# A gather-and-sum kernel for a graph network: gathers waited for in rows of nine, twelve one-hot buffers, sums ten batches later

**Trace summary.** How to read it: one execution, slowest core, us unless ns; L and a number is a source line. 1 busy time by engine, 2 the same in 40 slices (tenths; PEclk the granted TensorE clock), 3 DMA queues, 4 the chain that set the end, 5 groups by cost and what they waited for, 6 DMA issues and landing times. The chain is left out here.

```text
span 8270.5 us, 218958 instructions
## 1 busy us (share of the span) xinstructions
PE 6640.5 (80%) x59496; PEld 5658.8 (68%) x59895; DVE 6166.9 (75%) x20052; ACT 3275.4 (40%) x9071; POOL 4361.9 (53%) x5518
## 2 busy tenths in 40 slices
PE   5955577699788888888876988885988884997887
PEld 4855567666466666666675777774987774997775
DVE  7999888733477777777776777776877767887776
ACT  4743333344333333333334540003650005668995
POOL 0000366600277777777733557773657761666771
PEclk8975799899877777778788999998999996999996
DMA  0000466511244444444445877776887763887773
GB/s 24 2 2 1 106 153 151 128 37 37 58 106 107 106 106 105 107 106 106 106 128 187 287 263 208 208 201 170 338 314 204 208 191 120 333 338 216 208 208 118
DMA packets 640402, 1262.20 MB, mean 153 GB/s; under 512 B 121108, under 2 KB 179132, under 8 KB 639896
## 3 DMA queue, kind: packets, MB, share of 16 engines
q1 hardware_dynamic: 418919, 704.46, 25.8%
q0 software_dynamic: 199040, 544.46, 24.2%
q10 hardware_dynamic: 22196, 10.20, 0.4%
HBM read 780.96 MB, written 477.75 MB: 152 GB/s over the span
## 5 line engine op out<-in xcount | busy, mean ns | idle before, releaser
L1214 POOL DMA_INDIRECT GS<-t1d,KI x1564 | 1486.4, 950 | 547.8 <-issue 527.3
L1106 PE MATMUL PS<-w,GS 128*128 128x128 f32 x6128 | 795.2, 283 | 173.6 <-DVE AREA L1048 62.8
L1106 PE MATMUL PS<-w,AREA 128*128 128x128 f32 x6048 | 808.6, 283 | 156.9 <-DVE w L1005 62.3
L1106 PEld LDWEIGHTS PS<-w,GS 128*128 128x128 f32 x6128 | 728.6, 193 | 240.6 <-DVE w L1005 161.7
L1005 DVE TENSOR_TENSOR w<-PS,KI 128x512 f32<-128x512 f32 x964 | 666.4, 691 | 301.4 <-issue 282.7
L1106 PEld LDWEIGHTS PS<-w,AREA 128*128 128x128 f32 x6048 | 721.6, 191 | 244.0 <-DVE w L1005 138.7
L2549 PE MATMUL PS<-AREA 128*128 128x128 bf16 x13392 | 840.9, 219 | 23.0 <-ACT GS L2475 5.2
L2549 PEld LDWEIGHTS PS<-AREA 128*128 128x128 bf16 x13392 | 790.3, 98 | 78.7 <-issue 5.7
L2524 DVE TENSOR_SCALAR AREA<-PS,w 128x1024 bf16<-128x1024 bf16 x558 | 715.9, 1284 | 159.0 <-DMA w<-dend 81.4
L2493 POOL TENSOR_TENSOR AREA<-AREA,w 128x192 int32<-128x192 int32 x1116 | 528.1, 504 | 471.7 <-PE PS L2549 294.2
L1665 ACT ACTIVATE w<-PS,w 128x48 f32<-128x48 f32 x1564 | 341.6, 301 | 916.9 <-PE PS L1660 916.9
(11 more groups left out here) (431 smaller groups left out, 13976.7 us busy)
## 6 DMA issues: line engine op xcount, KB each, us to landing
xbuf<-GS SPq DMA_DIRECT2D x558, 512.0 KB
XR<-in_edge_attr SPq DMA_DIRECT2D x780, 256.0 KB
pbuf<-AREA SPq DMA_DIRECT2D x482, 256.0 KB
GS<-t1d,KI POOLq DMA_INDIRECT x1564
AREA<-t2d ACTq DMA_DIRECT2D x121, 64.0 KB
GS<-xbuf,KI POOLq DMA_INDIRECT x484
keyd<-AREA POOLq DMA_INDIRECT x482
AREA<-xbuf,KI POOLq DMA_INDIRECT x480
```

Source lines behind the costliest of these rows:

```text
L1106: i = e.matmul(PS[:, s % 3, 0:128], feats(s)[0:m, r, 0:D], SELW[s % 3][0:m, width * r:width * r + 128], start=(r == 0), stop=(r == 3))
L1214: e.indirect_dma_start(GS[0:m, s, r, 0:wide], None, table, bass.IndirectOffsetOnAxis(ap=idx[0:m, c:c + 1].bitcast(U32), axis=0)).then_inc( ...
```

**Timings so far.**

| | us |
|---|---|
| time, median of 3 runs (lowest to highest) | 8266.91 (8266.21 to 8271.84) |
| the profiled execution: its own time, and its span | 8272.17, 8270.5 |
| its granted TensorE clock, as a share of full speed | 0.876 |
| busy: TensorE / VectorE / ScalarE / GpSimd | 6640.5 / 6166.9 / 3275.4 / 4361.9 |

**Task.**

```python
# layer 2, with w a weight per edge from the degrees of its ends
agg_fwd = jax.ops.segment_sum(w[:, None] * x[col], row, num_segments=n)
agg_bwd = jax.ops.segment_sum(w[:, None] * x[row], col, num_segments=n)
# layer 3
msg = edge_attr[:, None] * node[src]
ssum = jax.ops.segment_sum(msg, dst, num_segments=n)
```

**Patch.** Each pass gets twelve one-hot buffers (in a free part of the area R) and twelve PSUM places, two in each of six banks. VectorE builds the one-hots of batch b and then adds the sum of batch b - 10. The marker on VectorE and `bd` are gone from the passes: GpSimd waits on TensorE's count of finished batches `mmd`, once for nine gathers, and for the last slot that the nine overwrite. Extra windows of a batch (rare) count on a semaphore of their own, `mmx`. TensorE multiplies ten dummy products at the start of a pass in place of two. The pass of layer 0 keeps a depth of three (`L0D = 3`), so `load_ea_deep` is not called; it is left out here, as is what the parameters change in the branches for layer 0.

```diff
-    def edge_pass(p, nb, tail, width, part, keys, feats, ready, rstep, ACC, weight=None, count=False, srel=False, un=UN):
-
-
-        acc, mmd, oh, bd, dv, kx = (p.sem(n) for n in ("acc", "mmd", "oh", "bd", "dv", "kx"))
-
-        SELW = [p.tile([128, 3 * width + 128]) for _ in range(3)]
+    def edge_pass(p, nb, tail, width, part, keys, feats, ready, rstep, ACC, weight=None, count=False, srel=False, un=UN,
+                  deep=3, slots=None):
+
+        LAG = deep - 1 if deep <= 3 else deep - 2
+        acc, mmd, mmx, oh, bd, dv, kx = (p.sem(n) for n in ("acc", "mmd", "mmx", "oh", "bd", "dv", "kx"))
+
+        SELW = list(slots or ())
+        SELW += [p.tile([128, 3 * width + 128])[:] for _ in range(deep - len(SELW))]
...
+        def place(q):
+            if deep <= 3:
+                return PS[:, q, 0:256]
+            return PS[:, q // 2, 256 * (q % 2):256 * (q % 2) + 256]
+
         def sel(e, s, kl):
-            return e.tensor_tensor(SEL[s % 3], num.unsqueeze(1).to_broadcast([128, 4, width]),
+            return e.tensor_tensor(SEL[s % deep], num.unsqueeze(1).to_broadcast([128, 4, width]),
                                    kl.unsqueeze(2).to_broadcast([128, 4, width]), ALU.is_equal)
 
...
             for t in SELW:
-                i = e.memset(t[:], 0.0)
+                i = e.memset(t, 0.0)
             link(i)
 
-            nu, na, nk, wp, wq = (reg(e, x_) for x_ in ("nu", "na", "nk", "wp", "wq"))
+            nu, na, nk, nx = (reg(e, x_) for x_ in ("nu", "na", "nk", "nx"))
+            ws = [reg(e, "ws") for _ in range(deep)]
             e.reg_mov(nu, 0)
-            e.reg_mov(na, 3)
+            e.reg_mov(na, deep)
             e.reg_mov(nk, 1)
+            e.reg_mov(nx, 1)
             e.nop().then_inc(kx, 1)
-            e.reg_mov(wp, 0)
-            e.reg_mov(wq, 0)
-            e.nop().then_inc(acc, 3)
-            get = unit_ranges(e, nb, part)
+            for w_ in ws:
+                e.reg_mov(w_, 0)
+            e.nop().then_inc(acc, deep)
+            get = unit_ranges(e, nb, part, vun)
             if count:
                 e.wait_ge(rz, 1)
 
...
-            def accumulate(q, wv, ends=True):
-                n_mm, n_acc = e.snap(nu), e.snap(na)
-                e.wait_ge(mmd, n_mm if ends else n_mm + 2)
+            def add(q, wv):
+                if count:
+
+                    both = AREA[:].rearrange("p (a n) -> p a n", a=3)[:, 0::2, bass.ds(wv, width)]
+                    return e.tensor_tensor(both, both, place(q).rearrange("p (a n) -> p a n", a=2)[:, :, 0:width], ALU.add)
+                return e.tensor_tensor(ACC[:, bass.ds(wv, width)], ACC[:, bass.ds(wv, width)], place(q)[:, 0:width], ALU.add)
+
+            def accumulate(q, wv, done, n_done):
+
+                n_acc = e.snap(na)
+                e.wait_ge(done, n_done)
                 e.wait_ge(acc, n_acc)
-                if count:
-
-                    both = AREA[:].rearrange("p (a n) -> p a n", a=3)[:, 0::2, bass.ds(wv, width)]
-                    i = e.tensor_tensor(both, both, PS[:, q, 0:256].rearrange("p (a n) -> p a n", a=2)[:, :, 0:width], ALU.add)
-                else:
-                    if ends:
-                        e.memset(TY[:], 0.0).then_inc(bd, 1)
-                    i = e.tensor_tensor(ACC[:, bass.ds(wv, width)], ACC[:, bass.ds(wv, width)],
-                                        PS[:, q, 0:width], ALU.add)
-                i.then_inc(acc, 1)
+                if not count and done is mmd and deep <= 3:
+                    e.memset(TY[:], 0.0).then_inc(bd, 1)
+                add(q, wv).then_inc(acc, 1)
                 e.reg_add(na, na, 1)
-                return i
 
             def step(b, s, it, last):
                 lo, hi = get(b, s, it, last)
...
                         sel(e, s, KX[:]).then_inc(oh, 1)
-                        e.reg_add(nu, nu, 1)
-                        accumulate(s % 3, wv, False)
+                        e.reg_add(nx, nx, 1)
+                        accumulate(s % deep, wv, mmx, e.snap(nx))
                         linked(e.tensor_scalar(KX[:], KX[:], float(width), None, ALU.subtract))
                 e.end_ifs()
                 sel(e, s, kl).then_inc(oh, 1)
-                e.reg_add(nu, nu, 1)
-                accumulate((s + 1) % 3, e.snap(wq, min_val=0, max_val=NN + 1))
-                e.reg_mov(wq, wp)
-                e.reg_mov(wp, lo)
+                if deep <= 3 or s % 2 == 0:
+                    e.reg_add(nu, nu, 1 if deep <= 3 else 2)
+                q = (s - LAG) % deep
+                accumulate(q, e.snap(ws[q], min_val=0, max_val=NN + 1), mmd, e.snap(nu))
+                e.reg_mov(ws[s % deep], lo)
                 if srel:
...
-            batches(e, nb, step)
-            for q, w_ in (((nb - 2) % 3, wq), ((nb - 1) % 3, wp)):
-                e.reg_add(nu, nu, 1)
-                accumulate(q, e.snap(w_, min_val=0, max_val=NN + 1))
+            batches(e, nb, step, vun)
+            for b in range(nb - LAG, nb):
+                n = b if deep <= 3 else min(b | 1, nb - 1)
+                accumulate(b % deep, e.snap(ws[b % deep], min_val=0, max_val=NN + 1), mmd, n + 1 + LAG)
             n_acc = e.snap(na)
...
             get = unit_ranges(e, nb, part, un)
-            for q in (1, 2):
+            e.nop().then_inc(mmx, 1)
+            for q in range(deep - LAG, deep):
                 if count:
-                    e.matmul(PS[:, q, 128:128 + width], ONE[:], SEL[2][:, 0, :], start=True, stop=True)
-                e.matmul(PS[:, q, 0:width], ONE[:], SEL[2][:, 0, :], start=True, stop=True).then_inc(mmd, 1)
-
-            def unit(s, m):
+                    e.matmul(place(q)[:, 128:128 + width], ONE[:], SEL[LAG][:, 0, :], start=True, stop=True,
+                             skip_group_check=True)
+                e.matmul(place(q)[:, 0:width], ONE[:], SEL[LAG][:, 0, :], start=True, stop=True, skip_group_check=True
+                         ).then_inc(mmd, 1)
+
+            def unit(s, m, done):
                 k = e.snap(ku)
                 e.wait_ge(oh, k)
                 e.wait_ge(acc, k)
                 for r in range(4):
-                    i = e.matmul(PS[:, s % 3, 0:128], feats(s)[0:m, r, 0:D], SELW[s % 3][0:m, width * r:width * r + 128],
-                                 start=(r == 0), stop=(r == 3))
+                    i = e.matmul(place(s % deep)[:, 0:128], feats(s)[0:m, r, 0:D], SELW[s % deep][0:m, width * r:width * r + 128],
+                                 start=(r == 0), stop=(r == 3), skip_group_check=True)
                 if count:
                     e.wait_ge(ohb, k)
                     for r in range(4):
-                        i = e.matmul(PS[:, s % 3, 128:128 + width], ONB[0:m, :], SELB[0:m, r, :],
-                                     start=(r == 0), stop=(r == 3))
...
-    GRING = 12
+    GRING, BURST, AGD, L0D = 12, 9, 12, 3
 
     def gslot(s):
 
         return GF[:, 512 * s:512 * s + 512] if s < 6 else R[:, 512 * (s - 6):512 * (s - 5)]
 
-    def gather_groups(p, bd, buf, idx, nb):
+    def gather_groups(p, buf, idx, nb):
 
         ready = [p.sem(f"g{s}") for s in range(GRING)]
 
...
         def _(e):
             for b in range(nb):
                 s = b % GRING
-                if b >= GRING:
-                    e.wait_ge(bd, b - GRING + 3)
+                if AGD == 3 and b >= GRING:
+                    e.wait_ge(p.sem("bd"), b - GRING + 3)
+                if AGD > 3 and b >= GRING and (b - GRING) % BURST == 0:
+                    e.wait_ge(p.sem("mmd"), min(b + BURST, nb) - GRING + AGD - 2)
                 e.indirect_dma_start(gslot(s), None, buf,
                                      bass.IndirectOffsetOnAxis(ap=idx[:, b:b + 1].bitcast(U32), axis=0)
                                      ).then_inc(ready[s], 16)
...
-        ready = gather_groups(p, p.sem("bd"), buf, idx, nb)
+        ready = gather_groups(p, buf, idx, nb)
         edge_pass(p, nb, 128, 128, part, keys, lambda s: gslot(s).rearrange("p (r f) -> p r f", r=4),
-                  ready, 16, ACC, weight=weight, un=GRING)
+                  ready, 16, ACC, weight=weight, un=GRING, deep=AGD,
+                  slots=[R[:, 512 * (6 + i):512 * (7 + i)] for i in range(AGD)] if AGD > 3 else None)
 
```

More of the change, by code:

```diff
@@ L994, in edge_pass @@
         if count:
-            SELB, ohb, rz = p.tile([128, 4, width], BF16), p.sem("ohb"), p.sem("rz")
+            NB_ = deep if deep > 3 else 1
+            SELB, ohb, rz = [p.tile([128, 4, width], BF16) for _ in range(NB_)], p.sem("ohb"), p.sem("rz")
         if srel:
@@ L999, in edge_pass @@
             sk, sr = p.sem("sk"), p.sem("sr")
+        vun = un if deep > 3 else UN
+        assert un % deep == 0 and vun % deep == 0
         num = PS[:, 7, 0:width] if not srel else IO[:, 0:width]
+        def place(q):
+            if deep <= 3:
+                return PS[:, q, 0:256]
+            return PS[:, q // 2, 256 * (q % 2):256 * (q % 2) + 256]
         def sel(e, s, kl):
```

(87 more changed lines are left out.)

**Predicted.** The prediction took GpSimd's gathers to bound the passes. Starts 45, end sums 9 and scaling 32, less 30 for fewer waits, gave +56 us; with some 10 for jitter, 8333 us, range 8268 to 8400.

**Outcome.** Run time went up by 2.7%.

| | us |
|---|---|
| time before, median of the runs beside it | 8267.11 |
| time after, median of 8 runs (lowest to highest) | 8489.52 (8485.11 to 8495.92) |
| ratio after / before, with its 95% interval | 1.0269 (1.0258 to 1.0281) |
| the profiled execution after: its own time, and its span | 8493.74, 8492.1 |
| granted TensorE clock after / before | 0.871 / 0.876 |

What follows compares the result with a forecast made beforehand.

Steps and rivals of the forecast that it cites:

- the sign: Whole kernel: slower, chance 0.70; faster was given 0.17 and within 0.2% 0.13.
- GpSimd sets the pace at 1.26 us a batch: Summing passes: a gather takes 0.96 us plus 0.30 between two, so nine take 11.3 us with or without waits.
- The strongest way to a faster kernel: Long rows: unwaited gathers come closer together, VectorE sets the pace, about 8190 us; faster had chance 0.17.
- The start of a pass costs 15 us: Start of each pass: the thirteenth gather waits for nine batches and starts about 15 us late, 45 us in three passes.
- the release of a row hides under its issuing: Steady state: the sixth batch is done at 10.7 us of a row, hidden under the 11.3 of nine gathers.
- The scaling adds 1.23 us to the way: Last pass: ScalarE's scaling makes the way 11.9 us, so 0.6 us for each of 53 rows, 32 us.
- 30 us are to be had from the waits before: Three passes: fewer waits save what gathers idle beyond 0.30 us each, an estimated 30 us.
- Ten sums left at the end of a pass: End of each pass: the sums left over add about 3 us a pass, 9 in all.
- 10 us of jitter: Allowance on top of the summed terms: some 10 us more time.

**Why the prediction had the sign right and the size wrong.**

The main cause of the measured loss, 222 us, is the row of nine in a ring of twelve slots: GpSimd waits once for nine gathers, and the nine overwrite slots up to that of the sixth batch of the row before. That leaves it three gathers, 4.08 us, to hide the way from the end of the sixth gather to the release of its slot, and that way takes 4.77 us in a row of the first pass and 6.36 in one of the third. With a wait ahead of every gather and all else of the change kept, the kernel took 8273.0 us, as the kernel before (ratio 1.0003); with rows of six it took 8288.2 us; with rows of nine put alone into the kernel before, 8645.4 us.

Point by point:

- *GpSimd sets the pace at 1.26 us a batch, and fewer waits don't quicken it.* Right. Inside a row of nine each gather still comes 0.30 us after the one before, with 0.96 us for itself. The strongest way to a faster kernel, closer gathers in long rows, did not show.
- *The start of a pass costs 15 us, 45 in three.* Right in kind, a quarter too large. The thirteenth gather waits 17.8, 17.9 and 17.7 us, where it waited 4.9, 5.0 and 4.7 before; less the small waits of 1 to 2 us a pass that followed there, about 11 us a pass, 34 in all. Ten dummy products took 4.2 us, less than the six assumed.
- *In the first two passes the release of a row hides under its issuing: the sixth gather ends at 7.6 us of a row, lands 2.1 us later, TensorE takes 1, which makes 10.7 us under the 11.3 of nine gathers.* This is the step that failed. It put the way from the end of the sixth gather to the next row at 3.1 us; the trace shows 4.77 us, and 4.08 are there (the sixth gather ends at 5 x 1.26 + 0.96 = 7.26 us of the 11.34). The product of the sixth batch starts 3.4 us after the end of its gather (median of the rows in either pass), takes 1.1, and GpSimd starts 0.27 us after its end. The 2.1 us were too short even for the transfers: a DMA share of 0.23 from 4946 to 4947 us was read as transfers that stop at 4946.2, while finer stretches show them until 4946.8, 2.6 us after the end of the gather. The rest lies between the transfers and the product: the data of the last gather of the third pass before the change moved until about 8087.8 us, and ScalarE, which waited for them, went on 0.4 us later. TensorE takes longer still; in 36 of the 60 rows of the first pass it was multiplying the batch before until then. The trace of the kernel before held the whole wait: with gathers and products counted through, a product began 3.6 us after the end of its gather in the first pass and 3.5 in the second (medians of all batches), which with 1.1 and 0.27 is about 5 us, more than 4.08. So what was forecast to be 0 became 1.07 us a row in 60 rows of the first pass and 0.83 in 52 of the second, 107 us (81.7 + 60.6 us of waits beyond 0.30 us a gather, less 17.5 us of start in each).
- *The scaling adds 1.23 us to the way, 0.6 us a row, 32 us.* The scaling was sized nearly right: the way is 6.33 us (median) in the third pass, some 1.5 us longer than in the others. The row's wait was too small by the error of the step before: 2.3 us a row, 120 us. Without the scaling the third pass's gathers went at the pace of the other two, 298 in 400 us in place of 264, and the time fell by 58 us in one run. TensorE's granted clock there is 0.88 in the mean, where it was 1.00 before and is 1.00 without the scaling. It can explain little of the wait: before the change, at 1.00, the third pass's products already began 4.9 us (median) after the end of their gathers, and with 1.1 and 0.27 that is the same 6.3 us.
- *30 us are to be had from the waits before.* The waits of the gathers beyond 0.30 us were 39.8 us before, about half of them at the starts; so some 21 us could go in mid-pass.
- *Ten sums left at the end of a pass, 9 us in three; 10 us of jitter.* The sums cost next to nothing, since VectorE's sums keep up with TensorE: VectorE ends a pass 1.0 to 1.2 us after the last product, 0.5 before the change. Jitter was not seen apart. Not forecast was that the pass of layer 0 ends 8 us earlier.

The lines for the transfers' end, at the start of the first pass and at the end of the third, before the change (stretches: length, busy PE, PEld, DVE, ACT, POOL; clock, DMA, GB/s; then ScalarE's start):

```profile
4946.20:4946.50 0.30, 0.00 (x0) 0.00 (x0) 0.30 (x2) 0.00 (x0) 0.00 (x0) 0.50 0.31 123
4946.50:4946.80 0.30, 0.17 (x1) 0.17 (x2) 0.28 (x4) 0.00 (x0) 0.00 (x0) 0.50 0.04 14
...
8087.60:8087.70 0.10, 0.10 (x3) 0.10 (x3) 0.10 (x2) 0.10 (x1) 0.00 (x0) 1.00 0.20 82
...
8088.18 1.28 ACT L1169 ACTIVATE GS<-GS,XR 128x128 f32<-128x128 f32 x4 [0.48 <-DMA GS<-xbuf,KI]
```

In sum 34 + 107 + 120 - 21 - 8 = 232 us against 222. Some 7 of the other 10 were no loss, as TensorE was behind at the end of the first pass in any case: its last product came 18.0 us after the last gather before the change and 10.9 after. So the sign came out right, but most of the loss came from waits that had been put at 0 and 32 us.

The depth, on which the prediction put only its start, costs nothing in mid-pass. The rows of nine by themselves, put into the kernel before, cost 375 us. The 153 us less in the changed kernel are explained by what releases a row: TensorE's own count, 0.27 us after the product, in place of VectorE's marker, 0.9 to 1.6 us after it (medians of the passes); the release was not tried alone.

The Trainium skill, page "DMA: Bandwidth & Descriptors", section "Anatomy of one DMA — SWDGE (gpsimd) path", gives a DMA of this kind a fixed cost of about 2.0 us, most of it spent after the last byte, until its landing is confirmed and the semaphore can count. By its fit, 2.0 us plus the bytes over 436 GB/s, an estimate for the 256 KB of a batch is 2.6 us. Counted from the end of the gather's instruction the trace is near that length, with 2.65 and 3.0 us to ScalarE's start for the first two gathers of a row of the third pass. It does not bear out that most of it comes after the last byte: the first of these two gathers starts at 7900.47 us and no data move until about 7902.1, 1.7 us later, while 0.4 us lay between the end of the transfers and ScalarE's start in the case above.

**What to carry to other kernels.**

A ring of R slots that is refilled in rows of n hides only the time of R - n refills, plus one gap; set that against the whole way from the end of a refill's issue to the release of its slot (landing as the waiting engine sees it, every stage of use, the restart), and take each stage from rows of the trace. While that time covers the way, a row costs nothing but a later start (rows of six in twelve slots: 15 us more than a wait ahead of every gather); where it doesn't, each row pays the difference. Let the engine that uses a slot last release it: a marker on an engine that follows lengthens the way. A deeper pipeline behind the ring gains nothing alone where the issuing engine sets the pace.

**What the runs showed of the hardware that was not expected.**

An indirect DMA of 128 descriptors takes GpSimd 1.26 us, 0.96 busy and 0.30 between two, with a semaphore wait ahead of it that is already satisfied or with none: the wait itself does not show. And the end of the gather's instruction is early in the life of the DMA: its data began to move 0.7 us later (from about 7902.1 us, after an end at 7901.43), and ScalarE, waiting for them, went on 2.65 and 3.0 us after the end; TensorE began the product 3.4 to 3.6 us after it in the first two passes (medians).
